# Score products of a 16-head attention issued on 32 array rows instead of 128

**Profile.** The page is one execution under the profiler, slowest core; times in us unless marked ns, Lnnn a source line. Parts: engine busy times, 40 slices in busy tenths (PEclk is TensorE's granted clock), DMA queues, the critical chain, the costliest instruction groups (busy, mean ns, idle before and its releaser), DMA issues.

```text
span 1113.2 us, 17125 instructions
## 1 busy us (share of the span) xinstructions
PE 921.1 (83%) x5122; PEld 497.7 (45%) x5123; DVE 730.9 (66%) x1867; ACT 486.3 (44%) x914; POOL 428.3 (38%) x285
## 2 busy tenths in 40 slices
PE   4635799898988988898988898899989888963996
PEld 1322354345434543364435443454345334323996
DVE  3446789398837884778567865787489648513443
ACT  2003046714671358126721674066506645632663
POOL 3516502742274136513462247223742322011655
PEclk9867899999999999989998999899999999985998
DMA  2000000000100010002000100011000000035442
GB/s 75 1 15 2 1 2 18 1 1 9 50 1 1 1 55 1 1 1 56 1 0 1 48 8 0 1 34 22 0 2 33 8 0 16 26 139 161 112 129 64
DMA packets 25564, 30.61 MB, mean 27 GB/s; under 512 B 4595, under 2 KB 20872, under 8 KB 25504
## 3 DMA queue, kind: packets, MB, share of 16 engines
q1 hardware_dynamic: 21600, 20.74, 6.8%
q0 software_dynamic: 3328, 8.41, 2.0%
q10 hardware_dynamic: 576, 0.79, 0.2%
HBM read 19.19 MB, written 10.73 MB: 27 GB/s over the span
## 4 chain that ended last, share of the span: by engine, by line
PE 39%; DVE 24%; issue 21%; POOL 9%; ACT 4%; POOLq 0%; DVEq 0%; DMA 0%; ACTq 0%; SPq 0%
DVE negmax L1428 10%; PE bank L841 8%; PE bank L1059 6%; PE bank L1020 5%; PE bank L1044 5%; PE bank L949 4%; PE bank L862 4%; POOL out L655 3%; PE bank L824 3%; DVE scores_m L1243 3%; DVE stats L1192 2%; DVE norm L1213 2%; ACT exps L761 1%; DVE rot L1284 1%; PE bank L888 1%
## 5 line engine op out<-in xcount | busy, mean ns | idle before, releaser
L761 ACT ACTIVATE exps<-bank 128x512 f32<-128x512 f32 x512 | 294.3, 597 | 261.3 <-PE bank L1044 255.7
L1428 DVE TENSOR_REDUCE negmax<-bank 128x1 f32<-128x512 f32 x512 | 341.4, 682 | 44.5 <-PE bank L1020 34.2
L1020 PE MATMUL bank<-kq_parts,q_quads 128*128 128x512 f32 x512 | 248.0, 491 | 66.2 <-DVE negmax L1428 61.8
L1044 PE MATMUL bank<-q_quads,kq_parts 128*128 128x512 f32 x512 | 252.6, 503 | 13.1 <-ACT exps L761 12.9
L1020 PEld LDWEIGHTS bank<-kq_parts,q_quads 128*128 128x128 f32 x512 | 97.7, 191 | 236.9 <-DVE negmax L1428 200.3
L535 POOL TENSOR_TENSOR rstd<-vareps,minus_half 128x4 f32<-128x4 f32 x40 | 40.7, 1019 | 375.6 <-DVE vareps L1206 375.6
L565 POOL TENSOR_TENSOR q_quads<-kq_parts,table 128x2048 fp32r<-128x2048 f32 x32 | 120.8, 3776 | 93.9 <-DVE kq_parts L1328 93.9
L841 PE MATMUL bank<-q_blocks,kT 128*128 128x512 f32 x256 | 142.0, 642 | 10.1 <-POOL q_blocks L543 7.3
L543 POOL TENSOR_TENSOR q_blocks<-qT,table 128x2048 f32<-128x2048 f32 x32 | 115.2, 3609 | 81.4 <-PE bank L841 75.2
L1059 PE MATMUL bank<-exps,vones 128*32 128x512 f32 x1024 | 136.8, 607 | 10.7 <-ACT yT L766 10.7
L1044 PEld LDWEIGHTS bank<-q_quads,kq_parts 128*128 128x128 f32 x512 | 95.8, 189 | 85.5 <-ACT exps L761 61.1
(11 more groups left out here) (165 smaller groups left out, 1108.2 us busy)
## 6 DMA issues: line engine op xcount, KB each, us to landing
q_blocks<-slots SPq DMA_DIRECT2D x40, 192.5 KB, 2.5
x<-in_x SPq DMA_DIRECT2D x8, 256.0 KB, 8.5
rows<-modulation SPq DMA_DIRECT2D x8, 256.0 KB, 8.4
q_quads<-shiftT SPq DMA_DIRECT2D x128, 4.0 KB
exps<-in_w SPq DMA_DIRECT2D x1, 2048.0 KB, 9.0
mod_bc<-modulation SPq DMA_DIRECT2D x8, 192.0 KB, 3.1
slots<-q_blocks SPq DMA_DIRECT2D x5, 192.5 KB, 5.7
slots<-q_blocks ACTq DMA_DIRECT2D x4, 192.5 KB, 5.5
```

What stands on the lines that cost most here:

```text
L761: nc.scalar.activation(exps[:, w % EXP_RING, j, :], bank[:, 2 + m % 2, :], ACT.Exp, scale=SCALE)\
L1020: mm(bank[:, a % 2, :], tile(q_quads[:, g, j], t), k_part(g), start=True, stop=True)\
L1044: mm(bank[:, 2 + m % 2, :], tile(k_part(g), t), q_quads[:, g, j], start=True, stop=True).then_inc(s2_mm, 1)
L1428: V.tensor_reduce(negmax[:, g, j, t:t + 1], bank[:, a % 2, :], AX, ALU.max, negate=True)\
```

**Old kernel.**

- time, median of 3 runs: 1116.68 us (1115.01 to 1116.95)
- profiled execution: 1115.37 us, span in the trace 1113.2 us
- TensorE busy: 921.1 us (83%)
- VectorE busy: 730.9 us (66%)
- ScalarE busy: 486.3 us (44%)
- GpSimd busy: 428.3 us (38%)
- mean granted clock of TensorE: 0.942 of 2.4 GHz

**Task.**

```python
B, N, D, H, E = (4, 128, 128, 16, 8)   # here with b = 8, n = 512
DK = D // H
qkv = (x @ w_qkv).reshape(b, n, 3, H, DK)
...
attn = jnp.einsum('bhnd,bhmd->bhnm', q, k) * (1.0 / np.sqrt(DK))
attn = jax.nn.softmax(attn, axis=-1)
y = jnp.einsum('bhnm,bhmd->bhnd', attn, v)
return y @ w_proj
```

**Modification.**

`query_quads`, its mask, its semaphore and the tile `q_quads` are gone. Both score products take head j's 32 rows (`head_rows`) of `kq_parts` as weights and as moving data, so that they are issued on 32 rows of the array. The DMA of the shift writes into the query half of `kq_parts`. The order of the maximum products within a group changes from head by head to tile by tile, with the head rotated by two, so that neighbouring products in TensorE's order are on different rows and different banks.

```diff
                 return following, s - (SLOTS - HEAD)
             return None, None
+        def max_head(a):
+
+            return a // (HJ * NT), a // HJ % NT, (a + HJ // 2) % HJ
+
         out_rows = out.rearrange("b s d -> (b s) d")
         block = ctx.enter_context(nc.Block())
...
                     sp.wait_ge(shiftT_ready, i * HG + g + 1)
                     for j in range(HJ):
                         r = QR * j + 3 * HD
-                        sp.dma_start(q_quads[r:r + 2, g, j, :].bitcast(F32),
+                        sp.dma_start(kq_parts[r:r + 2, 2 * g + 1, :].bitcast(F32),
                                      shiftT[2 * j:2 * j + 2, g % 2, :].bitcast(F32)).then_inc(shift_landed[g % 2], 16)
             load_mod(0)
...
                 nc.gpsimd.tensor_tensor(h[:, :, :], h[:, :, :],
                                         mod_bc[:, SB - GA, :].unsqueeze(1).broadcast_to([P, NT, P]), ALU.add)\
                     .then_inc(h_ready, 1)
-
-            def query_quads(row, g):
-
-                pool.wait_ge(parts_ready, row * 2 * HG + 2 * g + 2)
-                nc.gpsimd.tensor_tensor(q_quads[:, g], kq_parts[:, 2 * g + 1, :].bitcast(F32).unsqueeze(1)
-                                        .broadcast_to([P, HJ, S]),
-                                        const("quad_mask").unsqueeze(2).broadcast_to([P, HJ, S]), ALU.mult)\
-                    .then_inc(quads_ready, 1)
             def cross(row):
...
                     rsqrt(var_ready, rstd_ready, after * LNS + LN_H + 1)
                 if ahead is not None:
                     rsqrt(var_ready, rstd_ready, ahead * LNS + LN_X + 1)
-                if after is not None:
-                    query_quads(after, 0)
-                    query_quads(after, 1)
                 if ahead is not None:
                     cross(ahead)
-                if after is not None:
-                    query_quads(after, 2)
-                if ahead is not None:
                     for c in range(3):
                         query_blocks(ahead, c)
-                if after is not None:
-                    query_quads(after, 3)
             rsqrt(var_ready, rstd_ready, 1)
             pool.wait_ge(loaded, 16 * N_LOADS)
...
                 mm(bank[:, 4, P:P + NT * E], const("causal"), flat, start=True, stop=True)
                 mm(bank[:, 4, 2 * P:2 * P + NT * E], const("ones"), flat, start=True, stop=True).then_inc(counted, 1)
-            def k_part(g):
-                return kq_parts[:, 2 * g, :]
+            def head_rows(part, g, j):
+
+                return kq_parts[QR * j:QR * (j + 1), 2 * g + part, :]
             def max_scores(i, a, has_next):
-                g, j, t = a // (HJ * NT), a // NT % HJ, a % NT
-                if j == t == 0:
-                    pe.wait_ge(quads_ready, i * HG + g + 1)
+                g, t, j = max_head(a)
+                if a % (HJ * NT) == 0:
+                    pe.wait_ge(parts_ready, i * 2 * HG + 2 * g + 2)
                 if a >= 2:
                     pe.wait_ge(max_taken, i * NQ + a - 1)
                 elif has_next:
                     pe.wait_ge((qT_ready, kT_ready)[a], i + 2)
                 else:
                     pe.wait_ge(max_taken, i * NQ)
-                mm(bank[:, a % 2, :], tile(q_quads[:, g, j], t), k_part(g), start=True, stop=True)\
+                mm(bank[:, a % 2, :], tile(head_rows(1, g, j), t), head_rows(0, g, j), start=True, stop=True)\
                     .then_inc(max_mm, 1)
             def shift_rows(i, g, has_next):
...
                     pe.wait_ge(shift_landed[g % 2], i * 16 * HJ * 2 + 16 * HJ * (g // 2 + 1))
                 if m >= 2:
                     pe.wait_ge(exp_ready, i * NQ + m - 1)
-                mm(bank[:, 2 + m % 2, :], tile(k_part(g), t), q_quads[:, g, j],
+                mm(bank[:, 2 + m % 2, :], tile(head_rows(0, g, j), t), head_rows(1, g, j),
                    start=True, stop=True).then_inc(s2_mm, 1)
             def weighted_values(i, n, has_before):
...
                         stage.go_on(s)
                     row, a = max_tile(i, following, s)
                     if row is not None:
-                        g, j, t = a // (HJ * NT), a // NT % HJ, a % NT
+                        g, t, j = max_head(a)
                         dve.wait_ge(max_mm, row * NQ + a + 1)
                         V.tensor_reduce(negmax[:, g, j, t:t + 1], bank[:, a % 2, :], AX, ALU.max, negate=True)\
                             .then_inc(max_taken, 1)
```

More of the change, by code:

```diff
@@ L100 @@
 for _name, _n in (("ident", P), ("causal", P), ("blockdiag", P), ("head_mask", HEADS), ("cos", 4 * HD),
-                  ("sin", 4 * HD), ("k_sel", 3), ("q_sel", 3), ("quad_mask", HJ), ("rank", E), ("ones", P),
+                  ("sin", 4 * HD), ("k_sel", 3), ("q_sel", 3), ("rank", E), ("ones", P),
                   ("tile_starts", TILES), ("slot_tiles", SLOT_TILES), ("upto", E * E), ("tokens", TILES),
@@ L133, in constants @@
     put("q_sel", np.stack([np.choose(block, [1, -1, 1, 0]), np.choose(block, [0, 1, 0, 0]), 0 * p], -1))
-    put("quad_mask", p[:, None] // QR == np.arange(HJ)[None, :])
     put("rank", np.broadcast_to(np.arange(E) - E, (P, E)))
@@ L228, in build @@
         kq_parts = sb("kq_parts", [P, 2 * HG, S], F32R)
-        q_quads = sb("q_quads", [P, HG, HJ, S], F32R)
         negmax = sb("negmax", [P, HG, HJ, NT])
@@ L331, in build @@
         parts_ready = sem("parts_ready")
-        quads_ready = sem("quads_ready")
         max_mm = sem("max_mm")
```

**Outcome.** Run time went up by 16.4%.

The kernel after takes 1301.76 us (median of 4 runs, 1295.84 to 1325.42) against 1116.74 us: 1.164 times as long, 95% interval 1.159 to 1.170. Executions of one kernel spread with the granted clock (here from 1295.84 us at 0.761 to 1325.42 us at 0.740): the medians in this document are of all executions, the ratios and their intervals of the fast ones alone. The profiled execution has a span of 1294.0 us. TensorE is busy for 1109.2 us in place of 921.1, GpSimd for 307.7 in place of 428.3; VectorE (722.7 us) and ScalarE (488.2 us) do what they did. The mean granted clock of TensorE (the speed that the chip allows it, as a share of 2.4 GHz) is 0.761 in place of 0.942. Its two levels are 2.4 and 1.2 GHz (1.00 and 0.50 in the rows), so it stood at the lower one for 2 x (1 - 0.761) x 1294.0 = 618 us, before for 2 x (1 - 0.942) x 1113.2 = 129 us.

The account below looks back on a forecast made before the run. The prediction took the pace to alternate between TensorE working without a gap and a loop through VectorE's maxima. It summed 1117 + 35 - 5 - 5 = about 1142 us, between 1088 and 1172 us.

Parts of the forecast that it names:

- Strips of different rows overlap: TensorE's score products: two on different row strips should cost about 0.25 instead of 0.47 us, saving 0.2 us per pair.
- Changing the shape costs about 0.2 us: TensorE's array: behind strips the next full-array product costs 0.43 instead of 0.23 us, so each switch costs about 0.2 us.
- sum of 35 us: Net loss on TensorE's chain: some 25 groups per batch row at 0.2 us, 5 us a row, over seven rows.
- 25 groups: Slots on the chain with full-array work between their score products, per batch row; each gains 0.2 and pays 0.4 us.
- 10 more won elsewhere: Two gains of 5 us: pairs overlapping free in slots mostly paced by VectorE, and a shorter TensorE wait for query blocks.
- Each product streams as many columns as before, so nothing falls outside TensorE and GpSimd: Whole kernel: columns per product unchanged, VectorE and ScalarE keep 512 reads each, so no time falls outside TensorE and GpSimd.
- GpSimd's wait can shrink by 5 us: GpSimd's 120.8 us of lost copies are off the chain; only TensorE's 7.3 us wait for query blocks can shrink, by 5.

**Why the prediction was wrong.**

**The main cause.** TensorE's granted clock falls when its score products are cut to few rows. The change makes TensorE's 1024 score products work on 32 of its 128 rows, and with that its clock falls: from a mean of 0.942 to 0.761, 618 us of the span at 1.2 GHz in place of 129. The kernel took 1301.8 us in place of 1116.7. Idle time in the profile does not explain all of this: at one place the clock went from 1.00 to 0.50 behind 7 us with TensorE busy for 6.49 (93%), and later TensorE was busy for 6.52 of 7 us at 0.50, while the kernel before kept 1.00 through 7 us with 5.83 us busy (83%). With the strips put alone into the kernel before, the rest of the change left out, the kernel took 1389.6 us at a clock of 0.704; with strips of 64 rows, the same number of products, columns and changes of shape, 1211.4 us at 0.881; with full-array score products and a small strip product ahead of each maximum, more changes of shape than in the kernel after, 1192.8 us at 0.945. A change of shape is a step between products on the full array, on 32-column strips and on row strips. The number of rows at work separates the first two, and the clock follows it. By the prices below, the lower clock makes up about 164 of the 185 us lost.

**The sizes.** Time at the lower clock is 129 us in the kernel before. Strips of 64 rows cost 95.4 us with 159 us more at the lower clock (288 - 129), strips of 32 rows alone 273.6 us with 691 us more (820 - 129). The difference, 178.2 us over 532 us, makes 0.335 us lost per us at the lower clock, and leaves 95.4 - 159 x 0.335 = about 42 us for the changes of shape. The run with the small products gives nearly the same: 76.8 us for 939 more changes, so the 545 that the change adds (928 - 383) cost about 45 us. By these prices the kernel after, with 489 us more at the lower clock, loses about 164 us by the clock and some 42 by the changes of shape, which is 206 us; measured are 185, so about 20 us must have been won directly, by overlap and the missing copies. (Most of the 88 us that it gains on the strips alone comes through the clock as well: 618 us at the lower level in place of 820, at 0.335 us each 68 us.) This split is an estimate that rests on one price of the clock for all kernels. What the runs show without it is that 64 and 32 rows, with equally many changes of shape, lie 178 us apart, and that 939 more changes at an unchanged clock cost only 76.8 us.

**"Strips of different rows overlap": right.** At the full clock two strip products took 0.43 us together, one 0.42. The Trainium skill, TensorE: Matmul & The Clock Gate, in "Why this matters for your kernels", says that a product on 32 rows alone takes as long as one on 128 and that the gain is in concurrency; the trace agrees. With successive maxima on the same rows the kernel took 50.5 us longer (1352.3 us), about 40 of them through the clock by the price above (737 us at the lower level in place of 618).

**"Changing the shape costs about 0.2 us": right; in its sum of 35 us too many changes were counted.** A full-array pair took 1.05 us behind a strip in place of 0.86, a strip product 0.42 behind full-array work in place of 0.23. From such steps the prediction summed up the whole of the loss. It counted 25 groups in each of seven batch rows, each paying 0.4 us and winning 0.2 by overlap: 70 us paid and 35 won, 35 net, and 10 more won elsewhere, a loss of 25 us. The runs give 42 to 45 us paid and about 20 won. So the loss apart from the clock, about 21 us, is near the 25 of the forecast, in part by luck: both sides were counted too high. The Trainium skill, TensorEngine Tiling (Array Packing), in "Key Properties", states that a change of tiling mode drains TensorE; the 0.2 us agree with that.

**"Each product streams as many columns as before, so nothing falls outside TensorE and GpSimd": the step that failed.** The columns and the reads are as many, but the prediction concluded from them that TensorE works at its old speed. It priced every product at the full clock and put the clock's fall at nothing, without a reason, though the change takes three quarters of the rows from 1024 products. The missing term is about 164 us, nearly five times the 35 us that decided the forecast. The mean clock of before, 0.942, was on the page and had no part in the sum. The Trainium skill, TensorE: Matmul & The Clock Gate, in "What's actually happening", has the clock follow how busy TensorE has been. This case's trace shows that its busy time in the profile does not tell: it was busy for 92% of 21 us (601 to 622 us) and had 0.50 throughout.

**"GpSimd's wait can shrink by 5 us": not seen.** TensorE waits 7.7 us for the query blocks, before 7.3. Between the kernel with the strips alone (1389.6 us) and the kernel after with the maxima in the old order (1352.3 us) lie 37 us. They show a gain from dropping the copies and their signals that the chain of before did not promise; by the price above some 28 of them come through the clock (737 us at the lower level in place of 820), and why is open.

**What stays open.** A full-array product ahead of each maximum of the kernel after, meant to hold the clock up, gave 1667.2 us, and a clock of 0.720 in its quickest execution (1615.6 us). So more rows at work did not raise the clock there, and idle rows are not the whole story. What TensorE's clock takes from the empty time between shapes, when the products beside it are on strips, was not separated. Nor is it settled why moving the other stages behind both score products, with the same number of changes of shape, gave back 58.5 us (1243.2 us, clock 0.789); by the price above about half of it through the clock.

**What to carry to other kernels.**

Before products are cut to part of the array's rows, put the clock into the sum: rows filled with zeros add no columns to a product, and here they kept TensorE at 2.4 GHz nearly throughout. Row strips overlap where products on different rows follow each other; single ones between full-array products pay about 0.4 us for each block at the full clock, and here they lost the clock for everything beside them. Whether strips in long unbroken blocks would pay, and hold the clock, was not tried. Compare the granted clock of both kernels, stretch by stretch, ahead of any single instruction, as soon as untouched products last longer.

**What the runs showed of the hardware that was not expected.**

- TensorE, busy for 92% of 21 us, had a granted clock of 0.50 with 32-row products in its mix. Strips of 64 rows in place of 32, in otherwise the same kernel, moved the mean from 0.704 to 0.881.
- 939 additional changes of shape with full-array score products left the clock where it was (0.945 against 0.942) and cost 76.8 us.
- A full-array product ahead of each maximum of the kernel after lowered the clock further: 0.686 to 0.720 over four executions, where the kernel after had 0.740 to 0.761.
